# A three-stage sequence layer on one core: the setup's turn rearranged, the recurrence cut anew

## The edit

Setup: the pipeline has three parts; f and z of a turn are now made at the end of the turn that makes y and c. The norms of a turn's rows are made one turn ahead, for both groups at once, one small operation of them between the two operations of each substitution step. The projections of group 0 come before y, those of group 1 behind it, and the banks' orders of use follow. In the code, `keep_turned` and `rsqrt` stand in the program of ScalarE, `norm` in that of VectorE. Recurrence: GpSimd's share of the pieces, the sections' sizes and the place of `fold` are set anew, and the masked dots are laid out so that `gather` reads neighbouring elements.

```diff
-LAGS = 4
+LAGS = 3
...
-        b0 = bank(0, "ph pn1")
-        b1 = bank(1, "ya1-2 be0 be1 P")
-        b2 = bank(2, "ya0-2 q0 q1 ca1-2 Tq0 Tq1")
-        b3 = bank(3, "yb1-2 k0 k1 ca0-2 Tk0 Tk1")
-        b4 = bank(4, "z0-3 r0 r1 cb0-2 Tr0 Tr1")
-        b5 = bank(5, "yb0-2 v0 v1 cb1-2 P")
-        b6 = bank(6, "fa0-3 fa1-3 z1-3 w0 w1 A0 A1")
-        b7 = bank(7, "fb0-3 fb1-3 pn0 A0 A1")
+        b0 = bank(0, "pn1 ph--1")
+        b1 = bank(1, "be0 ya1-2 be1 P")
+        b2 = bank(2, "q0 ya0-2 q1 ca1-2 Tq0 Tq1")
+        b3 = bank(3, "k0 yb1-2 k1 ca0-2 Tk0 Tk1")
+        b4 = bank(4, "r0 r1 cb0-2 Tr0 Tr1 z0-2")
+        b5 = bank(5, "v0 yb0-2 v1 cb1-2 P")
+        b6 = bank(6, "w0 w1 A0 A1 fa0-2 fa1-2 z1-2")
+        b7 = bank(7, "pn0 A0 A1 fb0-2 fb1-2")
...
+                if live[0]:
+                    keep_turned(0)
+                rsqrt(0, s_var1, s_rstd1)
+                if live[0]:
+                    if live[1]:
+                        act.wait_ge(s_lt, i)
+                    keep_factors(0)
+                if live[0]:
+                    keep_turned(1)
+                rsqrt(1, s_var2, s_rstd2)
+                if live[0]:
+                    keep_factors(1)
...
+            def norm(i, part):
+                if part == 0:
+                    b0.wait_full(dve, i, "ph")
+                    statistics(hrow)
+                elif part == 1:
+                    means(0, 1, s_var1)
+                elif part == 2:
+                    half_variance(0, s_var1)
+                elif part == 5:
+                    square(0, s_rstd1)
...
+                elif part == 10:
+                    means(1, 9, s_var2)
...
+                elif part == 18:
+                    dve.wait_ge(s_dve, base + 14)
+                    for g in pair:
+                        dve.tensor_scalar(yn[g][:, :], yln[g][:, :], mv[:, g, 1, 0:1], rstd[:, 1, g:g + 1],
+                                          ALU.subtract, ALU.mult).then_inc(s_yn, 1)
...
                         chain(dve.tensor_tensor(to, lt[:, s, s + 1:B][:, :, None].broadcast_to([128, n, m]),
                                                 xi[:, s, CB:s + 1][:, None, :].broadcast_to([128, n, m]), ALU.mult))
                         made = chain.n
+                        if ahead:
+                            norm(i, s - CB)
                         chain.wait_for(made)
                         chain(dve.tensor_tensor(xi[:, s + 1:B, CB:s + 1], xi[:, s + 1:B, CB:s + 1], to, ALU.subtract))
...
     def plan(n):
 
         pieces = -(-n // 4)
-        shared = int(pieces * 0.42)
+        shared = 0 if pieces < 6 else round((0.38 if pieces < 12 else 0.46) * pieces)
...
     def cut(p):
 
-        b2, b1, a2 = (round(0.28 * p), round(0.2 * p), round(0.25 * p)) if p >= 4 else (0, 0, p // 2)
-        ends = [p - b2 - b1 - a2, p - b2 - b1, p - b2, p]
+        if p < 5:
+            a1, b1, b2 = int(p > 2), 0, 0
+        elif p < 12:
+            a1, b1, b2 = 1, round(0.36 * p), 0
+        else:
+            b1, b2 = round(0.2 * p), round(0.25 * p)
+            a1 = p - round(0.27 * p) - b1 - b2
+        ends = [a1, p - b1 - b2, p - b2, p]
+
+    def fold_at(p):
+        return -1 if p < 5 else int(p >= 12)
...
                 for k, (t, g) in enumerate(slots):
-                    n = t + 1
+                    m4 = -(-(t + 1) // 4)
+                    at = fold_at(len(plans[slots[k - 1][0]])) if k else None
+                    if at == -1:
+                        fold(*slots[k - 1])
...
-                        dve.tensor_tensor(xm[g][xh][:, 0:8 * n].rearrange("p (j s) -> p j s", j=8),
-                                          xb[g][xh][:, 0:8 * n].rearrange("p (j s) -> p j s", j=8),
-                                          own[:, :, None].broadcast_to([128, 8, n]), ALU.mult).then_inc(s_xm[g], 1)
+                        dve.tensor_tensor(by_step(xm[g][xh], m4),
+                                          by_key(xb[g][xh])[:, :, 0:4 * m4].rearrange("p j (m s) -> p j s m", s=4),
+                                          own[:, :, None, None].broadcast_to([128, 8, 4, m4]), ALU.mult
+                                          ).then_inc(s_xm[g], 1)
                     if k:
-                        multiply(*slots[k - 1], B2)
-                        late = len(sections[slots[k - 1][0]][B2]) > 0
-                        if not late:
-                            fold(*slots[k - 1])
-                    multiply(t, g, A1)
-                    if k and late:
-                        fold(*slots[k - 1])
-                    multiply(t, g, A2)
-                    multiply(t, g, B1)
+                        multiply(*slots[k - 1], sections[slots[k - 1][0]][B2])
+                    todo = [m for part in (A1, A2, B1) for m in sections[t][part]]
+                    if at is not None and at >= 0:
+                        own_products = [m for m in todo if plans[t][m] == "dve"]
+                        front = todo.index(own_products[at]) if at else 0
+                        multiply(t, g, todo[:front])
+                        fold(*slots[k - 1])
+                        todo = todo[front:]
+                    multiply(t, g, todo)
```

More of the change, by code:

```diff
@@ L592, in step @@
                         apart(sp, s_apart)
[L593 to L599, removed]
+                        store(y_scr, i - 2, g, yf[g][:, H:, :], y_stored[g])
+                if live[2]:
                     for g in pair:
@@ L620, in _, with project @@
             pe.wait_ge(s_zeroed, ZEROED)
-            def step(i, par, live):
+            def project(i, g):
+                bn[g].wait_emptied(pe, i, f"pn{g}")
+                b1.wait_free(pe, i, f"be{g}")
+                pe.matmul(b1.t[:, 0:2 * H], nT[g][:, :], wsT[:, 5 * HD:], start=True, stop=True
+                          ).then_inc(b1.full, 1)
+                b3.wait_free(pe, i, f"k{g}")
+                pe.matmul(b3.t[:, :], nT[g][:, :], wsT[:, HD:2 * HD], start=True, stop=True
+                          ).then_inc(b3.full, 1)
+                for b, use, k in ((b4, "r", 3), (b2, "q", 0), (b5, "v", 2), (b6, "w", 4)):
+                    b.wait_free(pe, i, f"{use}{g}")
+                    pe.matmul(b.t[:, :], nT[g][:, :], wsT[:, k * HD:(k + 1) * HD], start=True, stop=True
+                              ).then_inc(b.full, 1)
@@ new lines, in factors @@
+            def factors(i, g):
+                for k, b, use in ((1, b3, "Tk"), (2, b4, "Tr"), (0, b2, "Tq")):
+                    pe.wait_ge(s_kt, (i * 2 + g) * 3 + 3 + 1)
+                    b.wait_free(pe, i, f"{use}{g}")
+                    for hp in range(4):
+                        ins = pe.transpose(b.t[:, hp * 128:(hp + 1) * 128],
+                                           kt[g][k][:, 2 * hp:2 * hp + 2, :].rearrange("p h d -> p (h d)"),
+                                           ident[:, :])
+                    ins.then_inc(b.full, 1)
+                for b, use in ((b3, "Tk"), (b4, "Tr")):
+                    b.wait_emptied(pe, i, f"{use}{g}")
+                for b in ba:
+                    b.wait_free(pe, i, f"A{g}")
+                    apart(pe, s_apart)
+                for kind, hp in units_of:
+                    col = (kind * 4 + hp) * N
+                    for par_h, b in enumerate(ba):
+                        rows = slice(D * par_h, D * par_h + D)
+                        for a in pair:
+                            own = rT[g][rows, a, hp, :] if kind else kT[g][1][rows, hp, N * a:N * a + N]
+                            top, low = N * a, N * a + B
+                            pe.matmul(b.t[top:top + B, col:col + N], own[:, 0:B], own, start=True, stop=True)
+                            ins = pe.matmul(b.t[low:low + B, col:col + B], own[:, B:N], own[:, B:N],
+                                            start=True, stop=True)
+                        if (kind, hp) == units_of[-1]:
+                            ins.then_inc(b.full, 1)
@@ L623, in step @@
+            def step(i, par, live, ahead):
                 if live[0]:
-                    pe.wait_ge(s_hcol, i + 1)
-                    b0.wait_free(pe, i, "ph")
                     for g in pair:
[L627 to L647, removed]
+                        pe.wait_ge(s_yn, i * 2 + g + 1)
+                        bn[g].wait_free(pe, i, f"pn{g}")
@@ L648, in step @@
+                        pe.transpose(bn[g].t[:, 0:128], yn[g][:, :], ident[:, :]).then_inc(bn[g].full, 1)
+                if live[0]:
+                    project(i, 0)
                 if live[2]:
@@ L658, in step @@
                 if live[0]:
[L659 to L674, removed]
+                    project(i, 1)
                 if live[2]:
@@ L684, in step @@
                             ins.then_inc(b.full, 1)
-                if live[0]:
[L686 to L712, removed]
+                if ahead:
+                    pe.wait_ge(s_hcol, i + 2)
+                    b0.wait_free(pe, i, "ph")
+                    for g in pair:
```

(159 more changed lines are left out.)

187 lines of the change are left out of this document (64 added, 123 removed).

## The program it belongs to

```python
def _L0_attn_ref(x, W_slow, W_out, ln_gamma, ln_beta):
    normed = (x - mu) / jnp.sqrt(var + 1e-05) * ln_gamma + ln_beta
    qkvb = (normed @ W_slow.T).reshape(slen, bsz, H, 5 * D + 2)
    q, k, v, rk, rv, beta, rbeta = jnp.split(qkvb, ...)
    q, k, rk = softmax(q), softmax(k), softmax(rk)
    beta, rbeta = sigmoid(beta), sigmoid(rbeta)
    def fw_step(W, inp):                        # a linear delta rule: z from q, k, v, beta
        v_old = jnp.einsum('bhij,bhj->bhi', W, kt)
        W = W + (bt * (vt - v_old))[..., :, None] * kt[..., None, :]
        z = jnp.einsum('bhij,bhj->bhi', W, qt)
    def rec_step(carry, inp):                   # its query is made from its own last output
        R, h = carry
        qh = jax.nn.softmax(h, axis=-1)
        v_old = jnp.einsum('bhij,bhj->bhi', R, kt)
        R = R + (bt * (vt - v_old))[..., :, None] * kt[..., None, :]
        h = zt + jnp.einsum('bhij,bhj->bhi', R, qh)
    out = hs.reshape(slen, bsz, H * D) @ W_out.T
    return x + out
h = _L0_tok_ref(x, ...)                         # gated linear recurrence
h = h + _L0_attn_ref(_layernorm(h), ...)
h = h + _L0_ffn_ref(_layernorm(h), ...)
```

## Baseline

| | before |
|---|---|
| time, median of 3 runs | 4234.2 us (4232.59 to 4241.68) |
| the profiled execution: time / span | 4234.69 us / 4232.9 us |
| mean granted clock of TensorE | 0.834 |
| busy: PE / PEld / DVE / ACT / POOL | 2983.3 / 1976.1 / 3012.2 / 1357.1 / 2089.8 us |

### Its profile

The page is one execution under the profiler, slowest core; times in us unless marked ns, Lnnn a source line. Parts: engine busy times, 40 slices in busy tenths (PEclk is TensorE's granted clock), DMA queues, the critical chain, the costliest instruction groups (busy, mean ns, idle before and its releaser), DMA issues. The chain is left out here.

```text
span 4232.9 us, 149307 instructions
## 1 busy us (share of the span) xinstructions
PE 2983.3 (70%) x58961; PEld 1976.1 (47%) x58961; DVE 3012.2 (71%) x7524; ACT 1357.1 (32%) x3765; POOL 2089.8 (49%) x3245
## 2 busy tenths in 40 slices
PE   3326777777777777764777788888467778888782
PEld 1114555556665565652444444444244444444381
DVE  6988888988888898863445566777344556777665
ACT  2224444444454454432222222111222222211141
POOL 4546666766676676650122345555012234555504
PEclk7667888888888888875578999999568899999995
DMA  1000111111111111127000000000600000000151
GB/s 37 15 6 19 39 40 38 35 38 38 38 43 36 35 38 38 40 53 173 24 18 18 17 20 18 15 18 26 167 24 20 17 19 18 17 15 18 38 168 39
DMA packets 130412, 162.13 MB, mean 38 GB/s; under 512 B 17536, under 2 KB 94032, under 8 KB 128688
## 3 DMA queue, kind: packets, MB, share of 16 engines
q1 hardware_dynamic: 129712, 152.41, 13.4%
HBM read 76.92 MB, written 75.43 MB: 36 GB/s over the span
## 5 line engine op out<-in xcount | busy, mean ns | idle before, releaser
L1358 POOL TENSOR_TENSOR yprod<-ys,coef 128x512 f32<-128x512 f32 (+3 forms) x784 | 806.5, 1060 | 1290.0 <-ACT coef L1248 1290.0
L1204 PE MATMUL hsum<-yprod,fold 128*32 128x128 f32 x17408 | 801.6, 294 | 197.5 <-DVE yprod L1290 189.9
L1290 DVE TENSOR_TENSOR yprod<-ys,dots 128x512 f32<-128x512 f32 (+3 forms) x1392 | 871.7, 677 | 37.2 <-DMA ys<-y_scr 24.1
L1318 DVE TENSOR_TENSOR xmask<-xdots,own 128x8 f32<-128x8 f32 (+56 forms) x512 | 219.6, 429 | 758.8 <-PE xdots L1180 757.5
L1204 PEld LDWEIGHTS hsum<-yprod,fold 128*32 128x32 f32 x17408 | 436.6, 114 | 508.4 <-DVE yprod L1290 410.9
L1180 PE MATMUL xdots<-ks,qstat 128*32 128x8 f32 (+31 forms) x8192 | 596.4, 444 | 98.1 <-ACT qstat L1244 58.6
L1003 POOL TENSOR_TENSOR xi<-xi,prod 128x112 f32<-128x112 f32 (+29 forms) x992 | 400.0, 403 | 77.7
L1180 PEld LDWEIGHTS xdots<-ks,qstat 128*32 128x32 f32 x8192 | 260.0, 133 | 368.4 <-issue 161.8
L575 PE MATMUL bank<-rhs,xexp 64*64 64x64 f32 x8192 | 333.6, 251 | 137.3 <-POOL xexp L1010 80.0
L999 POOL TENSOR_TENSOR prod<-lt,xi 128x112 f32<-128x112 f32 (+29 forms) x992 | 360.7, 364 | 83.4 <-DVE lt L878 8.4
L575 PEld LDWEIGHTS bank<-rhs,xexp 64*64 64x64 f32 x8192 | 320.1, 165 | 155.7 <-issue 155.4
(11 more groups left out here) (208 smaller groups left out, 4831.6 us busy)
## 6 DMA issues: line engine op xcount, KB each, us to landing
k_scr<-rT SPq DMA_DIRECT2D x64, 256.0 KB, 2.2
y_scr<-yf SPq DMA_DIRECT2D x128, 128.0 KB, 2.3
z_scr<-zf SPq DMA_DIRECT2D x128, 128.0 KB, 2.3
ks<-k_scr SPq DMA_DIRECT2D x8, 2048.0 KB, 14.4
zring<-z_scr SPq DMA_DIRECT2D x128, 128.0 KB, 2.1
z_scr<-hring SPq DMA_DIRECT2D x128, 128.0 KB, 1.7
hrows<-z_scr SPq DMA_DIRECT2D x126, 128.0 KB, 2.6
ys<-y_scr SPq DMA_DIRECT2D x32, 384.0 KB, 13.9
```

The lines of the kernel that those rows point to most:

```text
L1204: ins = pe.matmul(ac[g][32 * q:32 * q + 32, 0:2 * D], fold4[:, rows_of(t + 1, m) // 32 - 1, :], yp[g][m % SLOTS][:, 2 * D * q:2 * D * q + ...
L1290: dve.tensor_tensor(yp[g][m % SLOTS][rows, :].rearrange("p (q r d) -> p q r d", q=4, r=2), ys[rows, :, m, 2 * g:2 * g + 2, :], dots_of(g)[ ...
L1318: dve.tensor_tensor(xm[g][xh][:, 0:8 * n].rearrange("p (j s) -> p j s", j=8), xb[g][xh][:, 0:8 * n].rearrange("p (j s) -> p j s", j=8), ow ...
L1358: pool.tensor_tensor(yp[g][m % SLOTS][rows, :].rearrange("p (q r d) -> p q r d", q=4, r=2), ys[rows, :, m, 2 * g:2 * g + 2, :], scale[:, : ...
```

## Timing with the edit

The kernel now needs 10.4% less time.

The changed kernel takes 3796.5 us (median of 4 runs, 3792.48 to 3802.16), against 4237.2 us for the kernel before on the same chip: a ratio of 0.896, with a 95% interval of 0.8945 to 0.8977. That is 441 us, where the forecast had summed 320 and, after a last discount, stated 304 (4234.2 less 3930).

The account below looks back on a forecast made before the run. It took VectorE to limit the setup and a chain of dependent operations, not a full engine, the recurrence. Gains of 95 + 65 + 120 + 40 = 320 us gave 3914 us, stated as 3930 us, between 3830 and 4070.

Parts of the forecast that it names:

- last discount: Whole kernel: in-order waits tend to eat such gains, so the summed 3914 us was stated as 3930 us.
- The setup, 3 us for each of 32 turns, 95 us: Setup: norms made for both groups at once between substitution steps cut a turn by about 3 us, 32 turns by 95.
- the last products, fa and fb: End of a setup turn: fa and fb take 5.2 us of TensorE, expected to finish before VectorE ends its substitution.
- Slots of 5 to 11 pieces, 1.1 us each: Recurrence: nothing but the mask stands ahead of the fold, so 1.1 us for each of 112 slots, 120 us.
- The shortest slots, 0.6 us each: Recurrence: the 64 shortest slots were put at 0.6 us each, 40 us.
- Slots of 12 pieces and more, 0.8 us each: Recurrence: an earlier fold saves some 1 us, TensorE's in-order sums hold back part; 0.8 us for 80 slots, 65 us.
- The strongest way to a slower end: ScalarE's second root waits, delaying fa, fb and z; a turn grows to 54 us, the recurrence gives only 60: 4350 us.

## Looking back

### Why the forecast of 3930 us had the direction right and the gain too small

The recurrence works in slots, one for each step and group. In a slot VectorE masks the dots of the query with the earlier keys, makes its products of four keys each (pieces), and closes the slot before with `fold`, on which the next query hangs. The main cause of the 441 us is the fold's place in the slots of 5 to 11 pieces: it went from behind two to four products to directly behind the mask, 2.1 us earlier, and these 112 slots became 2.05 us shorter each, 229 us in all. With two products put ahead of the fold again, and nothing else changed, the kernel took 4097.0 us instead of 3796.5.

- *The setup, 3 us for each of 32 turns, 95 us.* The sum held, in part by luck: the stage fell by 94.5 us, and with the recurrence of before the kernel took 4135.5 us against 4236.0. The way there was another. A common turn fell by 4.3 to 4.9 us, not by 3: the norms' operations take 5.3 us of VectorE instead of 8.0, and make the substitution only 3.6 us longer. But every third turn, at whose end the setup's loop starts a new round, grew from 50.1 to 52.3 us. From the seventh turn on a turn fell by 2.7 us on average; the first six fell by 4.6. The forecast expected the last products, fa and fb, to be done before VectorE ends its substitution (the column-by-column solving). In a common turn they ended with it. In the third they took 6.58 us instead of 5.21, with the clock granted at 0.50 to 0.56, and ended 4.0 us behind it. Then TensorE paused 3.54 us at the loop's new round, and the next projections, which now follow z, kept VectorE waiting 6.17 us. With six turns in a round, 22 us came back.
- *Slots of 5 to 11 pieces, 1.1 us each, since nothing but the mask stands ahead of the fold.* This is the term that was mis-sized; it measured 2.05 us. The mechanism was right. The size was set a little above the 0.8 us of the long slots, and rested on no row of a slot of this kind: the fold moved by 2.08 us there, and the slot gained nearly all of it. TensorE's in-order sums did hold something back: the fold waited 0.25 us for them on average, and the `turn` and the dots of the next query started 0.3 us later behind their inputs. But from their start to the mask the dots took 1.17 us instead of 1.42, with TensorE's clock at 0.99 of full speed instead of 0.89, and the forecast had left out the clock. With two products ahead of the fold the clock stood at 0.82, and the slots were longer than before.
- *The shortest slots, 0.6 us each.* They measured 1.07 us, 69 us in all. With the old sections and fold they went back to 186 us a pass, from 152 to 153, so here too sections and fold did it.
- *Slots of 12 pieces and more, 0.8 us each, by the earlier fold.* Wrong in mechanism and size: 39 us, 0.5 us each. With the old sections and fold put back these slots took 358.3 us a pass against 357.8, so the earlier fold gave nothing there: it came 0.54 us earlier, and the `turn` that places the next query on TensorE waited 0.56 us longer behind TensorE's in-order sums. The forecast had named these sums, but let them hold back only part. With GpSimd's old share alone put back the slots took 381.2 us. GpSimd's larger share carried that gain; in a slot of 13 pieces VectorE made seven products instead of eight.
- *A last discount of 16 us, since in-order waits eat such gains.* It pointed the wrong way for the sum, though in the long slots such a wait did eat the gain.
- *The strongest way to a slower end,* ScalarE's second root delaying the last products past the turn's end, did not come. In the long turn the root waited 0.62 us, and ScalarE then waited 2.44 us for TensorE's own factors. One turn in three was 2 us longer than before, not every one 5.5, and the recurrence gave 339 us, not 60.

TensorE's clock is told by the granted clock of the windows view. It was higher where TensorE idled less: in the second pass's slots of 5 to 11 pieces TensorE idled 108 us before, 73 us after and 156 us with two products put ahead of the fold, and the granted clock was 0.89, 0.99 and 0.82. The Trainium skill, "TensorE: Matmul & The Clock Gate", section "HAM oscillation — how this bites in real kernels", says that waits between bursts of matmuls let the clock fall to half speed again; the traces here agree in direction, with these three figures.

What was put back one by one does not add up exactly: sections and fold 287 us, share 54 us and layout 16 us make 357 us, against 339 for the whole recurrence; the surplus was not taken apart. How the fold's place and the clock divide the gain was not tried by itself either. The traces show only that the stretch behind the fold, up to the next mask, took 4.45 us before and 4.48 after in the slots of 5 to 11 pieces, so that the net gain lies ahead of the fold.

### What to carry to other kernels

In a recurrence, find the one operation on each in-order engine from which the next step's input hangs, and ask how much other work the program puts ahead of it: what can run while the next input is made belongs behind it. Size such a gain from rows of each kind of step, by the whole distance that the operation moves, and then ask what stands ahead of the next input's other operations: with 5 to 11 pieces 2.08 us of distance gave 2.05 us, with 12 and more 1.0 us gave 0.5, as TensorE's `turn` of the next query then waited behind sums. Look at TensorE's granted clock in that stretch as well. When work is moved to the end of a loop's round, check each turn by itself: an average hides that one turn in three pays.

### What the runs showed of the hardware that was not expected

- TensorE paused 3.2 to 3.8 us, with nothing to wait for, at each new round of the setup's loop, and VectorE waited up to 6.5 us behind it. The kernel before had pauses of 2.9 to 3.3 us at the same edge, and its turn there was only some 1.7 us longer than the others. With five rounds fewer the kernel was 22 us faster; the three pauses left took 4.1 to 4.6 us. The Trainium skill, "Runtime: NRT & Kernel Launch", section "Instruction fetch mechanics", says that a taken branch to code that is not held ready stalls the engine until that code is fetched; the pause agrees with that, but no run here separates the fetch from the loop's other work.
- `gather` reading every fourth float took 0.92 us in a slot of 52 keys, against 0.63 reading neighbours, with the clock granted at 1.00 both times. Put back alone, the old layout cost 16 us. The Trainium skill, "SBUF — State Buffer", section "Door 1: The DMA port swizzle", says that full bandwidth needs at least two accesses in one 16-byte line. A stride of four floats allows one a line, and the two times agree in direction.
